# A transformer kernel whose self-attention keys, values and line vectors are copied once by ScalarE and masked by GpSimd, with a 32-column self product and new orders

## The chip, the cores and the metric

The kernel runs on one core of a Trainium2 chip. The metric is the device time of one execution in microseconds (us), given as the median of the runs. Everything is in float32.

## The reference

The input x has 64 batches of 32 tokens with 128 features; the context has 64 batches of 257 tokens. There are two layers, each of three residual blocks: cross attention to the context, causal self attention, and a mixture of 8 experts of which each token uses two. Both attentions have 16 heads of 8 features. Layer 0 adds a mask to the cross attention and a bias from "lines" (Pluecker coordinates) to the self attention. Cut to what matters, with `softmax`, `heads` and the expert sums as usual:

```python
x = x + xattn0(layernorm(x), ctx, mask)
x = x + attn0(layernorm(x))       # plus the lines' bias
x = x + experts0(layernorm(x))
x = x + xattn1(layernorm(x), ctx)
x = x + attn1(layernorm(x))
x = x + experts1(layernorm(x))

def attn0(x):                      # attn1: the same without lines
    q, k, v = heads(x @ Wqkv + bqkv)
    lines = normalize(cross_terms(x @ W1p, x @ W2p))     # 6 per head
    logits = q @ k.T * dh ** -0.5 + (lines @ (lines @ J6.T).T) * scale
    logits = where(causal, -inf, logits)
    return merge(softmax(logits) @ v) @ Wout + bout
```

## The kernel before

The work is cut into 32 jobs: two layers times 16 groups of four batches, so that a job has 4 x 32 = 128 tokens. Job n belongs to layer 0 for n < 16 and to layer 1 above. Jobs run in three streams (n % 3); each stream has its own buffers, whose names end in 0, 1 or 2, and some share their place in the stream's big tile P. The experts of a layer come in parts of several jobs: the tokens are sorted by expert, scattered to DRAM (`rows`) by indirect DMAs of GpSimd, read back in tiles of 128, put through an expert and gathered (`yb`). The last two jobs run all eight experts densely.

Each job is a chain of steps, and each step has a piece on one or several engines: PE does matmuls and transposes, ACT (ScalarE) copies from PSUM and does exponentials, DVE (VectorE) does maxima, sums and normalisations, POOL (GpSimd) builds masked operands and the layer norm's scaling and issues the indirect DMAs, SP issues all other DMAs. What stands in which order on each engine is not written by hand: `build_order` runs a list scheduler in Python over all pieces, with a duration for each (`step_parts`), dependences (`all_tasks`) and priorities (the tables `BONUS`, `WHEN` and some more, which a search has set). Its result is five fixed orders; in the program each engine runs its own in order and waits on semaphores. PE, DVE and ACT share eight PSUM banks, which the same planner hands out.

The steps of the self attention of a job, which the change touches, are these:

- `qk`: two matmuls for queries and keys from the same `xnT`. ACT copies the queries to `qs` with their bias (L1283), and POOL spreads them: a 128x512 product of `qs`, repeated for each of four heads, with a mask of ones and zeros, to `spread` (L1000).
- `kself`: ACT copies the keys four times (L1291), each time scaled by one column of the constant `quad`, which is 1 for one quarter of the partitions and 0 elsewhere, with the bias in `kbias`. The four copies are KS, a quarter of the heads in each.
- `vself`: 16 matmuls of 128x32 with 32 columns each (L1159) put the values of all heads in one bank, and ACT copies four blocks of 32 partitions onto the diagonal blocks of `VB` (L1307), which was cleared once at the start (L942).
- `lines`, `linesN`, `linesU`, `linesT`, `jlines` (layer 0 only): projections, their cross terms and norm (L1015 to L1024 on POOL, with a power at L1024), a transpose, its product with the mask on POOL (L1028), and LK by four scaled copies on ACT (L1298).
- `sscore`: the scores (L1185), 4 matmuls of 128 columns in layer 1 and 8 in layer 0, then mask and maximum on DVE, subtraction on POOL (L1035) and the exponential on ACT (L1318).
- `sptrans`: a transpose on DVE (L1420). `snorm`: row sums, reciprocal and its transpose to `inverse`, all on DVE (L1424, L1426, L1428).
- `spv`: four matmuls of 128x128 with 128 columns (L1194), weights times values. Every head gets products with four heads' values, of which one is wanted.
- `norm` with m = 1: DVE picks the wanted one out of four by a masked sum (L1444 once, L1447 three times) and multiplies by `inverse` (L1454). `norm` with m = 0 does the same for the cross attention (L1441, L1447 three times, L1454).
- `oproj`: one matmul with the output weights (L1146), and DVE adds it to x (L1458).

Between the self attention's pieces the engines run the cross attention of other streams' jobs (scores L1118, maxima L1402 and L1406, exponentials L1269 and L1272, transposes L1125 and their copies L1280, values L1138) and the experts (L1226, L1234).

Of the kernel before, what the change touches and what calls it, by code (L numbers as in the profile page):

```python
# [30 lines left out]
GB = 4  # L31
# [47 lines left out]
for _n, _w in (("ident", 128), ("head_q", 4), ("head_n", 4), ("quad", 4), ("causal0", 32),  # L79
# [23 lines left out]
TILED = {"scores": 1, "pv": 2, "vself": 2}  # L103
# [19 lines left out]
def step_parts(kind, n, m):  # L123
# [4 lines left out]
        "tails": ((PE, .42), (DVE, .45)), "ktail": ((POOL, .17),), "ln": ((DVE, .46), (POOL, .79)), "xpb": ((POOL, .43),),  # L128
        "lnT": ((POOL, .45), (PE, TR + .02), (VACT, .16)), "qproj": ((PE, MM + .03), (VACT, .26)),
        "bq": ((POOL, 1.01),), "scores": ((PE, .56),), "soft": ((DVE, .41 - .075 * l), (VACT, .5 - .04 * l)),  # L130
        "ptrans": ((PE, 4 * TR + .03), (VACT, .47)), "pv": ((PE, .935),),
        "sel": ((DVE, .62), (POOL, .45)), "norm": ((DVE, 1.3),),
# [3 lines left out]
        "linesT": ((PE, TR + .02), (VACT, .16), (POOL, 1.03)), "jlines": ((PE, MM + .02), (VACT, 1.04)),  # L136
        "sscore": ((PE, 4 * MM * (2 - l) + .03), (DVE, 1.3), (POOL, 1.05), (VACT, .53)),
        "snorm": ((DVE, 1.15),), "sptrans": ((DVE, .62),), "spv": ((PE, 4 * MM),), "zero": ((SP, 2.4),),
        "route": ((PE, .16), (DVE, (.8 if l and is_dense(n) else 1.2) + .2 * l), (VACT, .2)), "gates": ((DVE, .75),),
        "sort": ((PE, .8), (DVE, 3.7)), "scat": ((POOL, 1.05),), "gath": ((POOL, 1.05),), "mix": ((DVE, 1.05),),  # L140
# [5 lines left out]
        "tdown": ((PE, 2 * MM * (l + 1) + .03), (DVE, .8 if kind == "tdown" and DENSE[n] else .22)),  # L146
# [19 lines left out]
def all_tasks():  # L166
# [19 lines left out]
    def attention(n):  # L186
# [41 lines left out]
        for m in range(2):  # L228
            add("xpb", n, m, *([("oproj", n, 0, DVE)] if m else x_from + [("bo", 0, 0, DVE)] +
                               ([("oproj", p, 1, DVE)] if again else [])))  # L230
            if m:
# [3 lines left out]
                if l == 0:  # L235
# [5 lines left out]
                add("sscore", n, 0, ("qk", n, 0, POOL), ("kself", n, 0, VACT),  # L241
                    *([] if l else [("linesT", n, 0, POOL), ("jlines", n, 0, VACT)]))
                add("sptrans", n, 0, ("sscore", n, 0, VACT))
                add("snorm", n, 0, ("sscore", n, 0, VACT))
                add("spv", n, 0, ("sptrans", n, 0, DVE), ("vself", n, 0, VACT))
            add("norm", n, m, *([("spv", n, 0, PE), ("snorm", n, 0, DVE)] if m else [("pv", n, PAIRS - 1, PE), ("sel", n, 0, POOL)]))
# [154 lines left out]
def problem():  # L401
# [23 lines left out]
    for k, (kind, n, m, e) in enumerate(names):  # L425
# [6 lines left out]
        elif kind == "kself":  # L432
# [70 lines left out]
STICK = 0.1211  # L503
EAGER, REACH, LAG = 125.0318539, 0.062, -84.3
# [57 lines left out]
def perceiver(nc, x_d, ctx_d, tail_d, mask_d, wsq_d, blob0_d, blob1_d, const_d, bcol_d, brow_d, rows_d, made_d, bias_d, out_d):  # L562
# [10 lines left out]
    with ExitStack() as ctx:  # L573
# [1133 lines left out]
```

## Time and profile before

| | |
|---|---|
| median of 3 runs | 950.37 us (949.94 to 955.55) |
| the profiled execution's own time | 946.36 us |
| its span, from the first to the last instruction | 944.6 us |
| PE busy | 821.4 us, 87% |
| DVE busy | 681.4 us, 72% |
| ACT busy | 683.9 us, 72% |
| POOL busy | 526.3 us, 56% |

The profile is of one execution. Each matmul of float32 stands in the trace as two records, so 512 records of L1159, say, are 256 matmuls. An engine's busy time leaves out waits and the issuing of DMAs by SP; the chain of waits follows the execution back from its last instruction, at each step to what released it.

### The profile page before, as it was taken

What the parts mean: (1) busy time and instruction counts of PE and PEld (TensorE: products, weight loads), DVE (VectorE), ACT (ScalarE), POOL (GpSimd) and SP (SyncE); (2) the same over time, 40 slices, a digit from 0 to 9 for tenths busy, and PEclk for the clock granted to TensorE, in tenths of its full rate; (3) what the DMA queues carried; (4) which work ended last, traced back from release to release, by engine and by line L of the source; (5) the groups of instructions that cost most, each with busy time, mean ns of one, the idle gap of its engine ahead of it and who ended that gap; (6) DMA issues with size and microseconds to landing.
All of it is one profiled execution on the core that took longest, in us unless ns stands there. A gap on an engine that the chain in (4) does not pass through costs nothing.

```text
span 944.6 us, 26105 instructions
## 1 busy us (share of the span) xinstructions
PE 821.4 (87%) x8568; PEld 648.7 (69%) x8568; DVE 681.4 (72%) x2425; ACT 683.9 (72%) x2235; POOL 526.3 (56%) x762
## 2 busy tenths in 40 slices
PE   6977788889788899997878899989887999999898
PEld 4655567657555687776555788766665777888797
DVE  3767577677677587877785787788876877746677
ACT  4974887798769666896686867878788786756242
POOL 6577556655667826268857442267467335256333
PEclk9999899799989999999799999999989999999999
DMA  8753012021041346302022365121141133598787
GB/s 233 245 147 113 24 47 68 5 66 46 31 130 55 116 140 184 101 22 85 20 76 78 91 175 156 48 84 44 44 170 57 44 122 105 154 278 249 231 286 254
DMA packets 73234, 109.19 MB, mean 116 GB/s; under 512 B 9232, under 2 KB 53392, under 8 KB 72976
## 3 DMA queue, kind: packets, MB, share of 16 engines
q1 hardware_dynamic: 69264, 99.67, 35.0%
q0 software_dynamic: 3840, 7.87, 2.8%
q8 instruction: 72, 1.18, 0.5%
q14 instruction: 58, 0.48, 0.2%
HBM read 92.02 MB, written 15.48 MB: 114 GB/s over the span
## 4 chain that ended last, share of the span: by engine, by line
PE 27%; DVE 20%; POOL 19%; ACT 14%; issue 12%; DMA 6%; SPq 1%; POOLq 0%; DVEq 0%; ACTq 0%
POOL rows L1044 5%; DVE heads L1447 4%; PE bank L1226 4%; ACT P L1269 4%; PE bank L1125 4%; PE bank L1234 4%; PE bank L1118 3%; PE bank L1185 3%; ACT PT L1280 2%; POOL lrn L1024 2%; POOL rstd L966 2%; ACT P L1272 2%; PE bank L1138 2%; POOL xn L973 2%; DMA yb<-made,row 2%
## 5 line engine op out<-in xcount | busy, mean ns | idle before, releaser
L1125 PE MATMUL bank<-cst,P 128*128 128x128 f32 x1024 | 163.5, 288 | 13.6 <-ACT P L1269 6.9
L1280 ACT COPY PT<-bank 128x512 f32<-128x512 f32 x256 | 151.1, 597 | 19.8 <-PE bank L1125 17.9
L1125 PEld LDWEIGHTS bank<-cst,P 128*128 128x128 f32 x1024 | 120.6, 148 | 48.4 <-issue 25.1
L1272 ACT ACTIVATE P<-bank,nmax 128x257 f32<-128x257 f32 x256 | 124.5, 493 | 36.5 <-DVE nmax L1406 35.5
L1269 ACT ACTIVATE P<-P,nmax 128x257 f32<-128x257 f32 x256 | 132.5, 524 | 22.7 <-DVE nmax L1402 22.3
L1402 DVE CUSTOM_DVE_ANT_0 P<-bank,maskb 128x257 f32<-128x257 f32 x256 | 111.5, 477 | 21.2 <-PE bank L1118 20.7
L1118 PE MATMUL bank<-KT,spread 32*128 32x257 f32 x1024 | 97.0, 448 | 33.3 <-ACT P L1272 5.9
L1406 DVE TENSOR_REDUCE nmax<-bank 128x1 f32<-128x257 f32 x256 | 96.9, 413 | 19.3 <-PE bank L1118 18.9
L1000 POOL TENSOR_TENSOR spread<-qs,cst 128x512 f32<-128x512 f32 x64 | 66.5, 1042 | 72.3 <-ACT qs L1283 38.1
L1226 PE MATMUL bank<-xgT,blob 128*128 128x128 f32 x704 | 93.0, 278 | 3.5 <-issue 2.7
L1234 PE MATMUL bank<-blob,hT 128*128 128x128 f32 x648 | 91.7, 281 | 3.5 <-DVE hT L1582 2.3
L1226 PEld LDWEIGHTS bank<-xgT,blob 128*128 128x128 f32 x704 | 84.8, 192 | 7.6 <-issue 5.5
L1234 PEld LDWEIGHTS bank<-blob,hT 128*128 128x128 f32 x648 | 79.8, 191 | 11.3 <-issue 7.6
L1054 POOL DMA_INDIRECT yb<-made,row x60 | 59.5, 991 | 43.6 <-DMA made<-yt 17.0
L1118 PEld LDWEIGHTS bank<-KT,spread 32*128 32x128 f32 x1024 | 43.7, 192 | 57.1 <-issue 43.2
L1044 POOL DMA_INDIRECT rows<-xnall,row x60 | 59.6, 993 | 34.7 <-issue 20.3
L992 POOL TENSOR_TENSOR xpb<-xall,bo 128x128 f32<-128x128 f32 x64 | 29.1, 458 | 83.9 <-DVE xall L1458 83.3
L1447 DVE SCALAR_TENSOR_TENSOR heads<-bank,cst,heads 128x128 f32<-128x128 f32 x192 | 67.4, 351 | 6.8
L1138 PE MATMUL bank<-PT,V 128*32 128x128 f32 x2048 | 70.3, 279 | 1.5 <-ACT PT L1280 1.2
L1094 PE MATMUL bank<-wsq,ctxT 128*128 128x128 f32 x512 | 69.3, 282 | 0.4 <-ACT P L1272 0.3
L1087 PE MATMUL bank<-ctxT,wsq 128*128 128x512 f32 x128 | 68.1, 630 | 1.6 <-DMA ctxT<-ctx_in 1.6
L1094 PEld LDWEIGHTS bank<-wsq,ctxT 128*128 128x128 f32 x512 | 63.6, 196 | 7.5 <-issue 6.4
(149 smaller groups left out, 1869.2 us busy)
## 6 DMA issues: line engine op xcount, KB each, us to landing
blob<-blob_in SPq DMA_DIRECT2D x58, 578.0 KB, 5.1
blob<-blob_in SPq DMA_DIRECT2D x46, 384.0 KB, 3.7
ctxT<-ctx_in SPq DMA_DIRECT2D x32, 512.0 KB, 3.6
maskb<-bias SPq DMA_DIRECT2D x52, 129.0 KB, 2.8
xg<-rows SPq DMA_DIRECT2D x88, 64.0 KB, 2.9
made<-yt SPq DMA_DIRECT2D x88, 64.0 KB, 3.4
bias<-hT SPq DMA_DIRECT2D x13, 129.0 KB, 2.6
hT<-mask_in SPq DMA_DIRECT2D x13, 128.5 KB, 2.2
```

The source lines that it names most:

```text
L1044: pool.indirect_dma_start(out=rows_d[p % 2], out_offset=bass.IndirectOffsetOnAxis(ap=row[p][:, k:k + 1], axis=0), in_=xnall[:, g, :], in_o ...
L1094: ins = nc.tensor.matmul(ps[:, k * 128:k * 128 + 128], ctxT[s][:, a:a + 128], w(f"v{l}"), start=True, stop=True)
L1118: nc.tensor.matmul(bank[bank_of[step, g]][:, 0:SK], BQ[s][rows, m, :, :], KT[s][rows, m, :], start=True, stop=True, tile_position=(32 * g, ...
L1125: ins = nc.tensor.transpose(ps[:, k * 128:k * 128 + 128], P[s][:, 2 * m + k // 2, (k % 2) * 128:(k % 2) * 128 + 128], ident)
L1226: ins = nc.tensor.matmul(ps[:, k * 128:k * 128 + 128], blob[q % NW][:, k * 128:k * 128 + 128], tokens, start=True, stop=True)
L1234: ins = nc.tensor.matmul(ps[:, 0:128], hT[:, q % NH, k * 128:k * 128 + 128], blob[q % NW][:, 512 + 128 * k:640 + 128 * k], start=(k == 0), ...
L1269: nc.scalar.activation(P[s][:, m, :], P[s][:, m, :], ACT.Exp, bias=nmax[s][:, m:m + 1], scale=-1.0, accum_out=sums[s][:, m:m + 1]).then_in ...
L1272: nc.scalar.activation(P[s][:, m, :], ps[:, 0:SK], ACT.Exp, bias=nmax[s][:, m:m + 1], accum_out=sums[s][:, m:m + 1]).then_inc(exp_done[s], 1)
L1280: nc.scalar.copy(PT[:, where, m % 2 * 512:m % 2 * 512 + 512], ps[:, :]).then_inc(pt_done[s], 1)
L1402: nc.vector.tensor_tensor_reduce(P[s][:, m, :], ps[:, 0:SK], mbias[s][:, b, :], mscale[s][:, b:b + 1], LOWEST, ALU.add, ALU.min, nmax[s][: ...
L1406: nc.vector.tensor_reduce(nmax[s][:, m:m + 1], ps[:, 0:SK], X, ALU.max, negate=True).then_inc(max_done[s], 1)
L1447: nc.vector.scalar_tensor_tensor(On[s], products[:, :, g, :], own[:, g:g + 1], On[s], ALU.mult, ALU.add).then_inc(on_done[s], 1)
```

## The change

1. `kself`: ACT copies the keys once, with the bias, to `flat[0]` (in the stream's P). POOL has a new piece: one 128x512 product of this copy, repeated four times, with `quad`, to KS.
2. `jlines` (layer 0): ACT copies once to `flat[1]`; a new POOL piece makes LK in the same way.
3. `vself`: ACT copies once, all 128 partitions, to `flat[2]`; a new POOL piece makes `VB`, now 16 blocks of 32 columns, one for each group of heads.
4. `spv`: for each batch and each quarter of the columns one matmul with a 128x32 operand and 32 columns (16), and then four matmuls with the constant `own_ones` and 128 columns, which give the sums of the weights in the same bank.
5. `snorm` is gone. `norm` with m = 1 is a reciprocal of the sums and a product, both from PSUM. The output weights of the self attention lose a permutation on the host.
6. PE waits for the POOL pieces (new semaphores `spread_done`, `spread_line`, `spread_value`) in place of ACT's.
7. The planner's durations are new for these steps and for some others (`lnT` on POOL .45 to .79, `norm` with m = 0 1.3 to 1.83), and so are all tables of priorities, hence the order of everything.

```diff
-        "oproj": ((PE, MM + .05), (DVE, .21)), "qk": ((PE, 2 * MM + .02), (VACT, .26), (POOL, 1.03)), "kself": ((VACT, 1.37),),
-        "vself": ((PE, .32), (VACT, .55)), "lines": ((PE, 3 * MM), (VACT, .38), (POOL, 1.5)),
+        "oproj": ((PE, MM + .05), (DVE, .21)), "qk": ((PE, 2 * MM + .02), (VACT, .26), (POOL, 1.03)), "kself": ((VACT, .26), (POOL, 1.03)),
+        "vself": ((PE, .29), (VACT, .26), (POOL, 1.03)), "lines": ((PE, 3 * MM), (VACT, .38), (POOL, 1.59)),
...
-EAGER, REACH, LAG = 125.0318539, 0.062, -84.3
+EAGER, REACH, LAG = 0.0446394, 0.0699, 84.67
...
-        VB = each("VB", [128, GB, 128])
+        VB = each("VB", [128, U, J, DH])
...
+        sST = [t.rearrange("p (b g) k -> p g b k", g=NGR) for t in sS]
...
-        kbias = sb("kbias", [128, 2, NGR])
+        flat = [[over_weights(s, 2, 128, 1, 512)[:, 0, 128 * k:128 * k + 128] for s in range(STREAMS)] for k in range(3)]
...
+                elif kind == "kself":
+                    pool.wait_ge(q_done[s], at(i, 3, 3))
+                    nc.gpsimd.tensor_tensor(KS[s], flat[0][s].rearrange("p (b k) -> p b k", b=GB).unsqueeze(2).broadcast_to((128, GB, NGR, S)),
+                                            c("quad").unsqueeze(1).unsqueeze(3).broadcast_to((128, GB, NGR, S)),
+                                            ALU.mult).then_inc(spread_done[s], 1)
...
+                elif kind == "vself":
+                    pool.wait_ge(vs_done[s], at(i, 1, 1))
+                    nc.gpsimd.tensor_tensor(VB[s][:, :, :, :], flat[2][s].rearrange("p (u d) -> p u d", u=U).unsqueeze(2).broadcast_to((128, U, J, DH)),
+                                            c("quad").unsqueeze(1).unsqueeze(3).broadcast_to((128, U, J, DH)),
+                                            ALU.mult).then_inc(spread_value[s], 1)
...
                     for b in range(GB):
-                        ins = nc.tensor.matmul(ps[:, 128 * b:128 * b + 128], VB[s][:, b, :], sS[s][:, 4 * b:4 * b + 4, :],
-                                               start=True, stop=True)
+                        for g in range(NGR):
+                            nc.tensor.matmul(ps[32 * g:32 * g + 32, 32 * b:32 * b + 32], VB[s][:, NGR * b + g, :, :],
+                                             sS[s][:, NGR * b + g, :], start=True, stop=True, tile_position=(0, 32 * g))
+                    for g in range(NGR):
+                        ins = nc.tensor.matmul(ps[32 * g:32 * g + 32, 128:256], c("own_ones"), sST[s][:, g, :, :],
+                                               start=True, stop=True, tile_position=(0, 32 * g))
                     ins.then_inc(attn_done[s], 1)
...
-                    for g in range(NGR):
-                        ins = nc.scalar.activation(KS[s][:, :, g, :], ps[:, 128:256].rearrange("p (b k) -> p b k", b=GB),
-                                                   ACT.Identity, bias=kbias[:, l, g:g + 1],
-                                                   scale=c("quad")[:, g:g + 1])
-                    ins.then_inc(q_done[s], 1)
+                    nc.scalar.activation(flat[0][s], ps[:, 128:256], ACT.Identity, bias=bc(f"sk{l}")).then_inc(q_done[s], 1)
...
-                    for j in range(J):
-                        rows = slice(32 * j, 32 * j + 32)
-                        ins = nc.scalar.copy(VB[s][rows, :, rows], ps[rows, 0:128].rearrange("p (b f) -> p b f", b=GB))
-                    ins.then_inc(vs_done[s], 1)
+                    nc.scalar.copy(flat[2][s], ps[:, 0:128]).then_inc(vs_done[s], 1)
...
-                elif kind == "snorm":
...
-                    nc.vector.tensor_reduce(sums[s][:, :], sP[s][:, :, :], X, ALU.add).then_inc(self_sum[s], 1)
...
-                    nc.vector.reciprocal(rsum[s][:, :], sums[s][:, :]).then_inc(self_sum[s], 1)
...
-                    nc.vector.transpose(inverse[s], rsum[s][:, :].unsqueeze(2).broadcast_to((128, U, DH))).then_inc(self_sum[s], 1)
+                elif kind == "norm" and m:
+                    dve.wait_ge(attn_done[s], at(i, 1, 1))
+                    both = bank[bank_of[("spv", n, 0), 0]]
+                    nc.vector.reciprocal(inverse[s], both[:, 128:256].rearrange("p (b s) -> p b s", b=GB)).then_inc(on_done[s], 1)
+                    dve.wait_ge(on_done[s], at(i, 7, 6))
+                    nc.vector.tensor_tensor(On[s], both[:, 0:128].rearrange("p (b s) -> p b s", b=GB), inverse[s],
+                                            ALU.mult).then_inc(on_done[s], 1)
```

The first place is POOL's queue while the first part of the experts is scattered, around job 9 of layer 0 (stream 0). `spread` is the queries spread by the mask, `lrn` the power for the lines, `P0<-P0,cst` a masked operand, DMA rows a scatter. Before:

```order
L1000 TENSOR_TENSOR spread0<-qs0,cst 128x512
L1024 TENSOR_TENSOR lrn0<-lss0,cst 128x16
L1000 TENSOR_TENSOR spread2<-qs2,cst 128x512
L1044 DMA rows0<-xnall,row0 2944x128
L1028 TENSOR_TENSOR P0<-P0,cst 128x512
L1044 DMA rows0<-xnall,row0 2944x128
L979 COPY KT1<-ktail 128x4
L1044 DMA rows0<-xnall,row0 2944x128 x3
L1009 TENSOR_TENSOR heads1<-heads1,vtail 128x128
L1044 DMA rows0<-xnall,row0 2944x128
L1035 TENSOR_TENSOR P0<-P0,nmax0 128x512
L1044 DMA rows0<-xnall,row0 2944x128 x7
```

In the changed kernel, with KS as `P0<-P0,cst` at L1034 and `VB0` at L1046:

```order
L998 TENSOR_TENSOR spread0<-qs0,cst 128x512
L971 TENSOR_SCALAR xnall<-xall,mv2,rstd2 128x128
L1034 TENSOR_TENSOR P0<-P0,cst 128x512
L962 TENSOR_TENSOR veps2<-mv2,cst 128x1
L964 TENSOR_TENSOR rstd2<-veps2,cst 128x1
L1046 TENSOR_TENSOR VB0<-P0,cst 128x512
L971 TENSOR_SCALAR xn2<-xall,mv2,rstd2 128x128
L1013 TENSOR_TENSOR P0<-P0 128x96
L1014 TENSOR_TENSOR P0<-P0 128x96
L1016 TENSOR_TENSOR P0<-P0 128x96
L1018 TENSOR_TENSOR P0<-P0 128x96
L1060 DMA rows0<-xnall,row0 2944x128
```

Before, the queries' product of job 9 is followed by the lines' power and the scatters; now its key and value products stand behind it, ahead of the next scatters, with layer norm pieces of streams 0 and 2 between them, and the lines' cross terms come behind these.

The second place is DVE's queue at the self attention of the same job 9. `heads` holds `inverse` and the result of a norm; ISA rows are maxima of the cross scores. Before, the sums and the transposes:

```order
L1424 TENSOR_REDUCE sums0<-P0 128x16
L1426 RECIPROCAL rsum0<-sums0 128x16
L1428 STREAM_TRANSPOSE heads0<-rsum0 128x128
L1420 STREAM_TRANSPOSE P0<-P0 128x512
L1402 ISA P2,nmax2<-bank6,maskb2 128x257
```

and a few maxima later the norms of job 10's cross attention (heads1) and job 9's self attention (heads0):

```order
L1441 SCALAR_TENSOR_TENSOR heads1<-bank1,cst,heads1 128x128
L1447 SCALAR_TENSOR_TENSOR heads1<-bank1,cst,heads1 128x128 x3
L1454 TENSOR_TENSOR heads1<-heads1 128x128
L1444 TENSOR_SCALAR heads0<-bank2,cst 128x128
L1447 SCALAR_TENSOR_TENSOR heads0<-bank2,cst,heads0 128x128 x3
L1454 TENSOR_TENSOR heads0<-heads0 128x128
```

In the changed kernel the transpose of the weights, the lines of job 10, the self norm of job 9 and the cross norm of job 11:

```order
L1426 STREAM_TRANSPOSE P0<-P0 128x512
L1459 TENSOR_REDUCE lss1<-P1 128x16
L1462 TENSOR_SCALAR lss1<-lss1 128x16
L1431 RECIPROCAL heads0<-bank4 128x128
L1433 TENSOR_TENSOR heads0<-bank4,heads0 128x128
L1443 SCALAR_TENSOR_TENSOR heads2<-bank3,cst,heads2 128x128
L1447 SCALAR_TENSOR_TENSOR heads2<-bank3,cst,heads2 128x128 x3
L1451 TENSOR_TENSOR heads2<-heads2 128x128
L1455 TENSOR_TENSOR xall<-bank6,xpb0 128x128
```

The three rows ahead of the transpose are gone, and the self norm is two rows where it was five, ahead of the cross norm of another stream.

## Rows read from the trace of the kernel before

**Rows 1.** The page's busy time, share of the span and instructions of each engine.

```profile
span 944.6 us, 26105 instructions
PE 821.4 (87%) x8568; PEld 648.7 (69%) x8568; DVE 681.4 (72%) x2425; ACT 683.9 (72%) x2235; POOL 526.3 (56%) x762
```

**Rows 2.** The chain of waits, shares of the span by engine, then by line.

```profile
PE 27%; DVE 20%; POOL 19%; ACT 14%; issue 12%; DMA 6%; SPq 1%; POOLq 0%; DVEq 0%; ACTq 0%
...
by line: issue 12.0%; POOL rows L1044 4.5%; DVE heads L1447 4.3%; PE bank L1226 4.0%; ACT P L1269 3.7%; PE bank L1125 3.6%; PE bank L1234 3.5%; PE bank L1118 2.8%; PE bank L1185 2.7%; ACT PT L1280 2.4%; POOL lrn L1024 2.1%; POOL rstd L966 2
```

**Rows 3.** Busy time by stretch: start:end, length, engines, granted PE clock, DMA.

```profile
240.00:300.00 60.00, 47.51 (x467) 34.67 (x468) 42.95 (x172) 45.22 (x150) 41.38 (x57) 0.91 0.24 73
300.00:360.00 60.00, 54.22 (x594) 44.82 (x592) 44.77 (x161) 40.78 (x135) 36.87 (x58) 1.00 0.43 125
440.00:460.00 20.00, 13.55 (x114) 9.64 (x112) 15.54 (x47) 10.79 (x36) 17.16 (x24) 0.79 0.13 41
```

**Rows 4.** Groups of ScalarE: busy us, mean ns of one, idle before.

```profile
L1291 ACT ACTIVATE P<-bank,kbias,cst 128x128 f32<-128x128 f32 x128 | 48.2, 467 | 0.1
L1307 ACT COPY VB<-bank 32x128 f32<-32x128 f32 x128 | 32.6, 255 | 5.1 <-PE bank L1159 3.7
L1298 ACT ACTIVATE P<-bank,cst 128x128 f32<-128x128 f32 x64 | 18.5, 384 | 2.7 <-PE bank L1174 2.6
L1314 ACT COPY P<-bank 128x128 f32<-128x128 f32 x16 | 4.4, 273 | 1.7 <-PE bank L1169 1.6
L1283 ACT ACTIVATE qs<-bank,bcol 128x128 f32<-128x128 f32 x32 | 11.8, 368 | 2.2 <-PE bank L1151 1.8
```

**Rows 5.** Groups of VectorE.

```profile
L1424 DVE TENSOR_REDUCE sums<-P 128x16 f32<-128x512 f32 x32 | 21.5, 671 | 5.1 <-ACT P L1318 5.1
L1426 DVE RECIPROCAL rsum<-sums 128x16 f32<-128x16 f32 x32 | 8.1, 253 | 1.1
L1428 DVE STREAM_TRANSPOSE heads<-rsum 128x128 f32<-128x128 f32 x32 | 10.0, 312 | 1.1
L1444 DVE TENSOR_SCALAR heads<-bank,cst 128x128 f32<-128x128 f32 x32 | 11.0, 344 | 7.6 <-PE bank L1194 7.3
L1447 DVE SCALAR_TENSOR_TENSOR heads<-bank,cst,heads 128x128 f32<-128x128 f32 x192 | 67.4, 351 | 6.8
L1454 DVE TENSOR_TENSOR heads<-heads 128x128 f32<-128x128 f32 x64 | 21.6, 337 | 6.7
L1458 DVE TENSOR_TENSOR xall<-bank,xpb 128x128 f32<-128x128 f32 x64 | 17.8, 282 | 6.7 <-PE bank L1146 6.4
L1374 DVE TENSOR_SCALAR hT<-hT 128x1 f32<-128x1 f32 x13 | 2.0, 153 | 0.4
```

**Rows 6.** Groups of TensorE matmuls.

```profile
L1194 PE MATMUL bank<-P,VB 128*128 128x128 f32 x256 | 37.6, 293 | 4.3 <-issue 2.7 <-ACT PT L1280 0.7 <-ACT P L1272 0.7
L1159 PE MATMUL bank<-wsq,xnT 128*32 128x32 f32 x1024 | 15.6, 206 | 0.0
L1138 PE MATMUL bank<-PT,V 128*32 128x128 f32 x2048 | 70.3, 279 | 1.5 <-ACT PT L1280 1.2
```

**Rows 7.** Groups of GpSimd.

```profile
L1000 POOL TENSOR_TENSOR spread<-qs,cst 128x512 f32<-128x512 f32 x64 | 66.5, 1042 | 72.3 <-ACT qs L1283 38.1 <-ACT qs L1263 33.6
L942 POOL MEMSET VB<- 128x512 f32 x3 | 1.6, 532 | 0.0
```

**Rows 8.** Waits by total: us, times, longest.

```profile
PE bank L1146 <- DVE heads L1454: 16.2, 29, 1.8
```

**Rows 9.** VectorE and GpSimd in order of time: start, us, instruction.

```profile
629.13 1.59 DVE L1454 TENSOR_TENSOR heads<-heads 128x128 f32<-128x128 f32 x1
629.52 1.05 POOL L1000 TENSOR_TENSOR spread<-qs,cst 128x512 f32<-128x512 f32 x1
```

**Rows 10.** Durations of L1454: min, median and max in ns.

```profile
L1454 DVE TENSOR_TENSOR heads<-heads x64: 291/293/1591, 37.5 to 915.7; 128x128 f32<-128x128 f32 x64
```

More of the change, by code:

```diff
@@ L102 @@
 MM, TR = 0.227, 0.1125
-TILED = {"scores": 1, "pv": 2, "vself": 2}
+TILED = {"scores": 1, "pv": 2, "vself": 2, "spv": 2}
 SWITCH = 0.1
@@ L145, in step_parts @@
                 ((PE, 4 * MM + .03), (relu_on(n, m) if kind == "tup" else DVE, 1.04))),
-        "tdown": ((PE, 2 * MM * (l + 1) + .03), (DVE, .8 if kind == "tdown" and DENSE[n] else .22)),
+        "tdown": ((PE, 2 * MM * (l + 1) + .03), (DVE, .6 if kind == "tdown" and DENSE[n] else .22)),
     }[kind]
@@ L240, in attention @@
                     add("jlines", n, 0, ("linesT", n, 0, VACT))
-                add("sscore", n, 0, ("qk", n, 0, POOL), ("kself", n, 0, VACT),
-                    *([] if l else [("linesT", n, 0, POOL), ("jlines", n, 0, VACT)]))
+                add("sscore", n, 0, ("qk", n, 0, POOL), ("kself", n, 0, POOL),
+                    *([] if l else [("linesT", n, 0, POOL), ("jlines", n, 0, POOL)]))
                 add("sptrans", n, 0, ("sscore", n, 0, VACT))
-                add("snorm", n, 0, ("sscore", n, 0, VACT))
-                add("spv", n, 0, ("sptrans", n, 0, DVE), ("vself", n, 0, VACT))
-            add("norm", n, m, *([("spv", n, 0, PE), ("snorm", n, 0, DVE)] if m else [("pv", n, PAIRS - 1, PE), ("sel", n, 0, POOL)]))
+                add("spv", n, 0, ("sptrans", n, 0, DVE), ("vself", n, 0, POOL))
+            add("norm", n, m, *([("spv", n, 0, PE)] if m else [("pv", n, PAIRS - 1, PE), ("sel", n, 0, POOL)]))
             add("oproj", n, m, ("norm", n, m, DVE), dve=[("xpb", n, m, POOL)])
@@ L431, in problem @@
             frees[k] = number["spv" if m else "pv", n, 0, PE]
-        elif kind == "kself":
+        elif kind == "kself" and e == VACT:
             frees[k] = number["qk", n, 0, PE]
@@ L1439, in _ @@
-                    k = at(i, 10, 5 * m)
-                    if m == 0:
-                        nc.vector.scalar_tensor_tensor(On[s], products[:, :, 0, :], own[:, 0:1], tailp[s], ALU.mult,
-                                                       ALU.add).then_inc(on_done[s], 1)
-                    else:
-                        nc.vector.tensor_scalar(On[s], products[:, :, 0, :], own[:, 0:1], None, ALU.mult).then_inc(on_done[s], 1)
+                    dve.wait_ge(pv_done[s], at(i, PAIRS, PAIRS))
@@ L1445, in _ @@
+                    dve.wait_ge(tail_done[s], at(i, 1, 1))
+                    products = (bank[bank_of[("pv", n, 0), 0]][:, :]
+                                .rearrange("p (b g s) -> p b g s", b=GB, g=NGR))
+                    k = at(i, 7, 0)
+                    nc.vector.scalar_tensor_tensor(On[s], products[:, :, 0, :], own[:, 0:1], tailp[s], ALU.mult,
+                                                   ALU.add).then_inc(on_done[s], 1)
                     for g in range(1, NGR):
```

157 lines of the change are left out of this document (71 added, 86 removed).

## Prediction

> **What bounds the kernel now.** I read the page's busy times first [rows 1]. No engine is full: TensorE (PE) is busy for 821.4 of 944.6 us, ScalarE (ACT) and VectorE (DVE) for 72%, GpSimd (POOL) for 56%. The chain of waits comes next [rows 2]: it runs through all four, PE 27%, DVE 20%, POOL 19%, ACT 14%. So the end is set by three streams of jobs that hand work from engine to engine, and a microsecond saved on one engine moves the end by a part of itself only. I take that part from the two views together, as the engine's share of the chain over its busy time: PE 255.0 / 821.4 = 0.31, DVE 188.9 / 681.4 = 0.28, ACT 132.2 / 683.9 = 0.19, POOL 179.5 / 526.3 = 0.34. These are averages, so I look at stretches [rows 3]. Between 300 and 360 us, with experts, PE is busy for 54.2 of 60 us at the full granted clock (1.00, 2.4 GHz). Between 240 and 300, in layer 0, it is busy for 47.5, with the clock at 0.91 in the mean (part of it at 1.2 GHz), and POOL for 41.4. Between 440 and 460 POOL is busy for 17.2 of 20 us and PE for 13.6 at 0.79: there POOL is the limit. The change puts work on that engine and takes it off the others, which is the whole question.
>
> **ScalarE.** Removed are the copies L1291, L1307 and L1298: 48.2 + 32.6 + 18.5 = 99.3 us [rows 4]. Added are 32 copies with bias of 128x128 (as L1283, 0.368), and 32 + 16 plain ones (as L1314, 0.273): 11.8 + 13.1 = 24.9 us. Net -74.4 us. ACT stands idle for only 0.1 us ahead of the 128 L1291: they come in a row with work queued behind them, so what goes is made up by exponentials and copies of other streams. At 0.19 it is worth -14.4 us.
>
> **VectorE.** `snorm` goes: L1424, L1426, L1428, 21.5 + 8.1 + 10.0 = 39.6 us [rows 5]. The self norm had L1444 (11.0), 96 of L1447 (33.7) and 32 of L1454 (10.8): 55.5 us. It gets a product like L1458, 32 x 0.282 = 9.0 us, and a reciprocal of 128x128 from PSUM that the trace does not show. The nearest row is L1426, 16 elements in 0.253 us. Below, it can cost no less than that. If each element costs as in a product (L1458 against the one element of L1374: 129 ns for 127, 1.0 ns each), it is 0.253 + 112 x 0.001 = 0.37 us. If all that L1426 has above L1374's 0.153 us were spent per element (6.3 ns), it is 0.153 + 128 x 0.0063 = 0.95 us. I take 0.37, as elements at 1 ns are what the other DVE rows show: 11.8 us. Net -39.6 - 55.5 + 9.0 + 11.8 = -74.3 us. At 0.28 that is -20.6 us. But L1447 has a share of its own in the chain, 4.3% or 40.6 us of its 67.4 busy [rows 2, 5], which is 0.60, and PE waits 16.2 us for the last step of norms [rows 8]. With 0.60 for the norm (-55.5 + 20.8 = -34.7 us, -20.9) and 0.28 for `snorm` (-11.0) the term is -31.8 us.
>
> On the reciprocal I set row against rule. The Trainium skill (VectorE: DVE Perf Modes, "First, the fixed hardware budget") says that it runs as an iterative divide with a repeat count of 8. By that rule the long end, 0.95 us, would be the price; L1426 allows either, so it is a rival below.
>
> **TensorE.** The four matmuls L1194 of a job take 37.6 us in all, 1.17 us a job [rows 6]. The 16 small ones that replace them have the form of L1159 (128x32 operand, 32 columns), 15.6 us for 32 jobs. The four with 128 columns are a quarter of a step of L1138, whose 1024 matmuls make 64 steps in 70.3 us: 1.10 / 4 = 0.27 us, 8.8 us for 32 jobs. Sum 24.4, net -13.2 us, at 0.31 -4.1 us. The ends: 15.6 if the sums are hidden (-22 us busy), and 5/4 of 37.6 = 47 if narrow ones save nothing (+9.4). I take the middle since both rows are of the same tile shape. The granted clock I leave as it is.
>
> **GpSimd.** Added are 32 KS, 32 VB and 16 LK products of 128x512, the form of L1000, 1.042 us: 80 x 1.042 = 83.4 us [rows 7]; the clearing of VB (1.6 us) goes. Net +81.8 us, 526 to 608 us, 64% of the span. At 0.34 that costs +27.9 us. The LK and KS pieces are like L1000 in shape; VB is in runs of 8, which no row has: below it is no cheaper than writing alone (L942, 0.532), above I allow 2.08 us, which would add 33 us of POOL and 11 us of span.
>
> **What moves and what the new waits hold up.** In place one of the orders, POOL at job 9 now has the key and value products behind the queries' product, each waiting for an ACT copy, and behind them stand layer norm pieces of streams 0 and 2, the lines of job 9 and the scatters. A late copy on ACT would delay all of these. The path of one job changes little: before, the scores waited for 4 x 0.467 = 1.87 us of ACT while POOL spread the queries (1.04); now for one copy and two POOL pieces, 0.37 + 2 x 1.04 = 2.4. In layer 0 the lines' keys lose 3 of 4 L1298 (1.15 us) and gain 1.04. The values gain 1.04 - 0.75 = 0.3 us but are early. Behind `spv` the norm shrinks from 0.34 + 3 x 0.35 + 0.34 = 1.73 us to 0.65. Place two shows this: two rows for five, and the cross norm of another stream right behind. So the latency of a job goes down by about half a microsecond, and the sum is one of queues. The planner's other new durations and the redrawn order I cost at nothing: the jobs and the parts of the experts follow each other as before. If that is false it may go either way by some microseconds.
>
> **The sum.** By the averages: -14.4 - 20.6 - 4.1 + 27.9 = -11.2 us. With the norm at its own share: -14.4 - 31.8 - 4.1 + 27.9 = -22.4 us. I take -16, in between, since L1447's share also comes from cross norms, where more waits. The profiled execution took 946.4 us, 1.8 above its span, so this gives 930.4; the median of the runs is 4.0 us above that execution (950.4), and the forecast is 934.4 us. Its own range, with both sums and the small ends of the unknown costs, is 926 to 941.
>
> **Rivals.**
> 1. The relief counts more. ACT queues are full where L1291 stands (idle 0.1 us), and a layer 0 stretch has PE idle for 12.5 of 60 us [rows 3]. If ACT's share is 0.39 in place of 0.19, another -14.4 us: 920 us. Against it: POOL is as full in the same stretches.
> 2. The reciprocal is slow, 0.95 us: 0.58 x 32 = 18.6 us more on DVE, at 0.28 to 0.60 +5 to +11 us: 942 us. For it stands the 0.253 us for 16 elements, 0.1 above one element's.
> 3. POOL becomes the bound in layer 0 (the slower side). There it gets 48 of the 80 products, 50 us, 3.1 us a job, on top of 41.4 of 60 us between 240 and 300, and of 17.2 of 20 between 440 and 460, where scatters, gathers and the lines' power queue. If each of these 50 us moved the end in full, in place of 0.34, it would add 33 us: 967 us. It cancels the gain where layer 0's share passes 0.34 + 16/50 = 0.66, and makes the kernel slower by over 1% from 0.85. Against it: outside such stretches POOL waits a lot, 72.3 us ahead of L1000 alone [rows 7].
> 4. GpSimd holds VectorE up. L1454 takes 0.293 us in the median and 1.591 once [rows 10]; that once, from 629.13, a POOL product ran from 629.52 to 630.57, and L1454 ended 0.15 us after it [rows 9]. Its inputs both lie in SBUF. If each of the 80 new products held DVE up for half its length, 80 x 0.52 = 42 us, at 0.28 +11.6: 946 us. Against it: the mean over all 64 is only 0.044 us above the median, and 32 of these exposed instructions go, as the new norm reads PSUM. The Trainium skill (GPSIMD Engine Reference, Specifications) has it that GpSimd shares its SBUF interfaces with VectorE and contends with instructions that have two SBUF inputs; by that rule, the trace agrees with its 1.59 us.
>
> **How the numbers follow.** Chances: the forecast 0.47, rival 1 0.19, rival 2 0.13, rival 3 0.15, rival 4 0.06. A change of 1%, 9.5 us, is about what a measurement of this kernel can tell from none: faster lies below 940.9 and slower above 959.9. Of the forecast 0.38 is faster and 0.09 within; rival 1 is faster; rival 2 straddles the bound, 0.04 and 0.09; rival 4 is within; of rival 3, 0.12 is slower and 0.03 within. That makes 0.61, 0.27 and 0.12. The range of 915 to 960 takes in rivals 1, 2 and 4 and the weaker half of 3, and leaves out less than 2 in 10.
>
> **What would show it.** ACT should fall to about 610 us busy, DVE to 607, PE to 808, POOL rise to 608. The reciprocal's mean tells 0.37 from 0.95 at once. The new POOL products should have a mean of 1.04 us. If POOL is the bound, its share of the chain rises well above 19% + 3%, and the layer 0 stretches grow longer while those from 540 us on shrink. If rival 4 holds, the means of DVE instructions with two SBUF inputs move away from their medians. The forecast is wrong in its basis if the busy times come out as said and the span does not go down: then the average shares say nothing on this change, and the waits of PE before L1146 and the scores will show what took the place.

## The result and the profile after

The changed kernel takes 918.6 us in the median of four runs (914.5 to 920.3), against 950.2 us before (four runs, 947.2 to 955.6): a ratio of 0.9655, with a 95% interval of 0.9599 to 0.9712. The forecast was 934.4 us, a gain of 1.7%; the gain is 3.5%, inside the stated range but twice the forecast. The profiled execution took 917.1 us.

The page's busy times, which answer to [rows 1], and the chain of waits by engine, which answers to [rows 2]:

```profile
span 915.3 us, 27761 instructions
...
PE 800.1 (87%) x9592; PEld 628.2 (69%) x9592; DVE 639.1 (70%) x2233; ACT 611.0 (67%) x1995; POOL 605.1 (66%) x837
...
PE 41%; DVE 18%; POOL 16%; issue 10%; ACT 8%; DMA 6%; SPq 0%; POOLq 0%; DVEq 0%; ACTq 0%
```

The busy times moved as the terms of the sum said for ACT (611, said 610) and POOL (605, said 608). DVE is at 639 where 607 was said: 18.6 of the 32 us are the reciprocal, and most of the rest lies in small instructions with both inputs in SBUF, which took longer than before (rival 4 below). PE is at 800 where 808 was said. The chain did not do what was feared: POOL has 79 us more to do and a smaller share of the chain (16%, was 19%), PE has a larger one (41%, was 27%).

Groups of lines, which answer to [rows 4 to 7] (busy us, mean ns of one, idle before):

```profile
L1034 POOL TENSOR_TENSOR P<-P,cst 128x512 f32<-128x512 f32 x32 | 33.3, 1040 | 0.0
L1046 POOL TENSOR_TENSOR VB<-P,cst 128x512 f32<-128x512 f32 x32 | 33.3, 1039 | 1.8 <-ACT P L1314 1.6
L1431 DVE RECIPROCAL heads<-bank 128x128 f32<-128x128 f32 x32 | 30.4, 951 | 9.5 <-PE bank L1214 9.5
L1433 DVE TENSOR_TENSOR heads<-bank,heads 128x128 f32<-128x128 f32 x32 | 9.3, 292 | 1.1
L1211 PE MATMUL bank<-P,VB 128*32 128x32 f32 x1024 | 15.2, 202 | 10.3 <-issue 9.0 <-ACT P L1292 0.6 <-DVE P L1426 0.3
L1214 PE MATMUL bank<-P,cst 128*32 128x128 f32 x256 | 15.1, 293 | 0.0
```

The POOL products cost what L1000 did, the one in runs of 8 too. The reciprocal took 951 ns, the long end of its bounds. The 16 small matmuls took 15.2 us, as taken from L1159. The 15.1 us of the four for the sums must not be added to them, since the two groups overlap: a group's busy time counts every moment in which one of its own matmuls runs. The timeline of one job (start, us, instruction) shows it:

```profile
99.70 0.43 PE L1211 MATMUL bank<-P,VB 128*32 128x32 f32 x29
99.95 0.28 PE L1214 MATMUL bank<-P,cst 128*32 128x128 f32 x1
99.95 0.21 PE L1211 MATMUL bank<-P,VB 128*32 128x32 f32 x3
99.98 0.43 PE L1214 MATMUL bank<-P,cst 128*32 128x128 f32 x7
```

All 40 records together run from 99.70 to 100.41, 0.71 us. It is 0.71 to 0.73 us in 29 of the 32 jobs and 1.01 to 1.09 in the other three, 24.0 us in all, where 24.4 was said and where the four matmuls of before took 37.6 [rows 6]. The 10.3 us of idle time ahead of L1211 are mostly one gap of 7.5 us in front of its first job, for which the profile shows no wait; `both_undone`, below, has one of 7.3 us in the same place, so it comes with the new order, and its cause stays open.

Busy time by stretch, before and after (start:end, length, then PE, PEld, DVE, ACT, POOL, granted PE clock, DMA):

```profile
60.00:300.00 240.00, 195.89 (x1995) 142.42 (x1996) 169.45 (x662) 184.32 (x593) 149.95 (x217) 0.91 0.21 63
```

```profile
60.00:300.00 240.00, 191.98 (x2426) 142.00 (x2425) 155.36 (x605) 165.14 (x522) 185.38 (x254) 0.95 0.23 69
440.00:460.00 20.00, 16.56 (x222) 12.22 (x221) 10.23 (x28) 11.80 (x38) 18.96 (x25) 0.93 0.14 39
```

In the first lies the worry of rival 3: layer 0 has POOL busy for 185 of 240 us, 35 more, yet this part of the work is not slower. Where POOL was nearly full, 440 to 460 us [rows 3], it is fuller still (19.0 of 20), and PE works 16.6 us there in place of 13.6, with the granted clock at 0.93 in place of 0.79. (The stretches begin and end at the same times in both runs, but the changed kernel is 10 to 24 us further on in its work there, as the next lines show.) Three milestones, the first and last of the two-step product of layer 0's experts and the dense experts at the end (min/median/max in ns, first and last start), before and after:

```profile
L1578 DVE TENSOR_TENSOR hT<-hT,bank x46: 420/420/422, 322.0 to 616.9; 128x256 f32<-128x256 f32 x46
L1599 DVE SCALAR_TENSOR_TENSOR xall<-yt,gates,xall x16: 351/352/353, 911.0 to 942.2; 128x128 f32<-128x128 f32 x16
```

```profile
L1575 DVE TENSOR_TENSOR hT<-hT,bank x46: 420/420/423, 312.5 to 593.2; 128x256 f32<-128x256 f32 x46
L1596 DVE SCALAR_TENSOR_TENSOR xall<-yt,gates,xall x16: 350/352/354, 877.7 to 913.0; 128x128 f32<-128x128 f32 x16
```

The changed kernel is 9.5 us ahead at the first expert tile of layer 0, 23.7 at the last and 33.3 at the first dense one: the gain is spread over the whole run.

### The profile page after: what moved, and what is told of

It is laid out like the page before. It is cut to its first block, busy times and chain, and to the rows that moved or that the text cites. A ratio compares the mean times of both kernels' runs of the same rounds, so it can differ in the third digit from the quotient of the medians.

```text
span 915.3 us, 27761 instructions
## 1 busy us (share of the span) xinstructions
PE 800.1 (87%) x9592; PEld 628.2 (69%) x9592; DVE 639.1 (70%) x2233; ACT 611.0 (67%) x1995; POOL 605.1 (66%) x837
## 4 chain that ended last, share of the span: by engine, by line
PE 41%; DVE 18%; POOL 16%; issue 10%; ACT 8%; DMA 6%; SPq 0%; POOLq 0%; DVEq 0%; ACTq 0%
PE bank L1246 6%; PE bank L1141 6%; PE bank L1254 5%; PE bank L1134 4%; POOL rows L1060 4%; PE bank L1201 4%; DMA yb<-made,row 3%; PE bank L1154 3%; DVE P L1408 3%; PE bank L1103 3%; PE bank L1110 2%; ACT P L1289 2%; DVE heads L1431 2%; ACT PT L1300 2%; POOL rstd L964 2%
## 5 line engine op out<-in xcount | busy, mean ns | idle before, releaser
L1141 PE MATMUL bank<-cst,P 128*128 128x128 f32 x1024 | 155.5, 283 | 10.6 <-ACT P L1292 5.5
L1300 ACT COPY PT<-bank 128x512 f32<-128x512 f32 x256 | 148.6, 594 | 21.6 <-PE bank L1141 20.0
L1141 PEld LDWEIGHTS bank<-cst,P 128*128 128x128 f32 x1024 | 114.9, 143 | 49.0 <-issue 29.4
L1134 PE MATMUL bank<-KT,spread 32*128 32x257 f32 x1024 | 93.9, 436 | 15.2 <-ACT PT L1300 5.1
L1154 PE MATMUL bank<-PT,V 128*32 128x128 f32 x2048 | 72.8, 284 | 5.2 <-ACT PT L1300 4.5
L1154 PEld LDWEIGHTS bank<-PT,V 128*32 128x32 f32 x2048 | 55.0, 113 | 20.1 <-ACT PT L1300 10.2
```

Of the source, the lines that this page charges most:

```text
L1134: nc.tensor.matmul(bank[bank_of[step, g]][:, 0:SK], BQ[s][rows, m, :, :], KT[s][rows, m, :], start=True, stop=True, tile_position=(32 * g, ...
L1141: ins = nc.tensor.transpose(ps[:, k * 128:k * 128 + 128], P[s][:, 2 * m + k // 2, (k % 2) * 128:(k % 2) * 128 + 128], ident)
L1154: ins = nc.tensor.matmul(ps[32 * g:32 * g + 32, 128 * b:128 * b + 128], V[s][:, 2 * b + k, 32 * g:32 * g + 32], PTH[:, place_of[n, b][0], ...
L1300: nc.scalar.copy(PT[:, where, m % 2 * 512:m % 2 * 512 + 512], ps[:, :]).then_inc(pt_done[s], 1)
```

## The experiments

All ratios are to the kernel before, run beside it on the same chip, with their 95% interval. Different experiments ran on different chips, on which the kernel before took 945 to 950 us; so where two runs are compared, the ratios count, and a difference "by the ratios" is their difference times 947 us. Letters name theories: A, the average shares of the prediction; B, ACT was tight and POOL has slack; C, the new order brought the gain; the others stand with their runs.

**In the order of the changed kernel, one half undone, or both.** The planner's orders are kept; only what the pieces emit is changed. `act_masks`:

```diff
-                    nc.scalar.activation(flat[0][s], ps[:, 128:256], ACT.Identity, bias=bc(f"sk{l}")).then_inc(q_done[s], 1)
+                    for g in range(NGR):      # likewise LK and VB; no GpSimd products
+                        ins = nc.scalar.activation(KS[s][:, :, g, :], ..., bias=kbias[:, l, g:g + 1], scale=c("quad")[:, g:g + 1])
```

> The changed kernel in its own order, but ScalarE makes KS, LK and VB itself with four copies each, as before, and the 80 new GpSimd products are gone. Theory A (average shares): ScalarE gains 74 us of work at about 0.15, +11 us, and GpSimd loses 83 us at 0.34, -28 us: about 902 us. Theory B (the ScalarE queue was the tight one and GpSimd has slack): +12 to +25 us, 930 to 943 us. Theory C (the new order brought the gain): within 8 us of 918.6.

`old_norm` (the four 128x128 matmuls, row sums right behind `sptrans`, five-step norm):

```diff
-                    nc.vector.reciprocal(inverse[s], both[:, 128:256]...)
-                    nc.vector.tensor_tensor(On[s], both[:, 0:128]..., inverse[s], ALU.mult)
+                    # L1424 to L1428 of before, then L1444, three L1447, L1454
```

> The changed kernel in its own order, with the self product of four 128x128 matmuls, the row sums, their reciprocal and transpose, and the five-step norm of before. VectorE gets back about 55 us of work (the reciprocal took 951 ns), TensorE about 7 us. Theory A: 55 x 0.28 + 7 x 0.31 = +17 us, 936 us. Theory B: the norm lies on the path of every stream, 0.6 for the norm: +22 to +30 us, 941 to 949 us. Theory C: under 8 us, below 927 us.

`both_undone` is the two edits together, which leaves the instructions of before in the new order.

> The instructions of before (four ScalarE copies, old self product, old norm) in the order of the changed kernel. What it lacks to 950 us is what the new order and its durations are worth by themselves. Theories A and B: 943 to 955 us, since the order follows the same plan. Theory C: 930 us or less.

Measured: `act_masks` 950.1 us (1.006, 1.002 to 1.010), `old_norm` 962.9 us (1.021, 1.013 to 1.030), `both_undone` 991.4 us (1.050, 1.042 to 1.058). The first is against A and C; it goes B's way, but 7 us beyond B's range. The second is 14 us worse than even B allowed. The third fits no theory as put: the old instructions are 5% slower in the new order than in their own (47 us by the ratios). Its five orders are those of the changed kernel piece by piece; only the three steps of `snorm`, which the new plan has no place for, stand right behind `sptrans` in it and in `old_norm`, so a part of the loss may be theirs. The chain of `act_masks` shows what the copies do there:

```profile
PE 35%; ACT 29%; DVE 13%; issue 10%; POOL 7%; DMA 5%; SPq 1%; POOLq 0%; DVEq 0%; ACTq 0%
```

ACT has 29% of the chain in place of 8%, for 74 us more of work (684.6 busy, 611.0 in the changed kernel). In `old_norm`, PE waits 39.9 us for the last step of norms, where it waited 10.6 + 7.0 in the changed kernel:

```profile
PE bank L1162 <- DVE heads L1455: 39.9, 37, 2.2
```

```profile
PE bank L1162 <- DVE heads L1433: 10.6, 20, 1.5
...
PE bank L1162 <- DVE heads L1451: 7.0, 10, 1.4
```

**The new instructions with the old tables.** `old_tables` swaps back STICK, EAGER, REACH, LAG, BONUS, WHEN, WHEN_PART and LAG_TILE.

> The changed kernel's instructions and durations, with the priority tables of before in the planner (the three new GpSimd pieces have no entry in the bonus table). Theories A and B: 918 to 930 us, the untuned tables cost a little. Theory C: 935 us or more.

Measured: 963.4 us (1.020, 1.013 to 1.028). Theory C's number came, and 45 us (52 by the ratios) lie between two orders of the same instructions. The old tables were searched for other pieces and durations and have no entry for the three new GpSimd pieces, so this is an untuned order, not a fair rival of the new one.

**In the order of before, each part alone.** These keep the planner and tables of before. `o_act` issues one copy for each group of four and leaves out three quarters of KS, LK and VB:

```diff
-                    for g in range(NGR):
+                    for g in range(1):
                         ins = nc.scalar.activation(KS[s][:, :, g, :], ...
```

> The kernel before in its own order, with one copy of 128x128 by ScalarE in place of each group of four (KS, LK, VB), so that ScalarE has 74 us less work and GpSimd nothing more; it leaves out three quarters of KS, LK and VB. Theory A (average shares): 74 x 0.19 = -14 us, about 935 us. Theory B (the ScalarE queue was the tight one): -25 to -35 us, 915 to 925 us. Theory D (an order is tuned to its durations, relief alone turns into waits): less than 8 us, above 941 us.

> The order of before, ScalarE's four copies as before, but the new self product with its sums and the new norm; the separate row sums are gone. VectorE has 55 us less, TensorE 7 us. Theory A: -17 us, 932 us. Theory B, the mirror of what undoing it cost: -30 to -44 us, 905 to 920 us. Theory D: under 8 us, above 941 us.

> The order of before with only the copies changed: ScalarE copies once, and GpSimd has the 80 new products, put behind the queries' product and the lines' product in its order; old self product and norm. Theory A: -14 + 28 = +14 us, 963 us. Theory B (GpSimd has slack): -15 to -30 us, 918 to 933 us. Theory D: the 80 products push others back, 965 us or more.

> All instructions of the changed kernel in the order of before, with the 80 new products put in by rule as in the run above. Theory A, with the reciprocal at its measured 951 ns: -14 - 15 - 2 + 28 = -3 us, 946 us. Theory B: 905 to 925 us, no more than 8 us from the changed kernel, so that the new order is worth little. Theory D: 950 us or more, so that only the order drawn for the new instructions brings their gain.

The 80 products of the last two were put in by rule:

```diff
+    for step in orders[POOL]:
+        pool.append(step)
+        if kind == "qk": pool += [("kself", n, 0), ("vself", n, 0)]
+        if kind == "linesT": pool.append(("jlines", n, 0))
```

Measured: `o_act` 937.9 us (0.992, 0.989 to 0.994), `o_norm` 933.6 us (0.987, 0.982 to 0.992), `o_shift` 999.5 us (1.056, 1.050 to 1.063), `o_all` 984.5 us (1.041, 1.033 to 1.050). Relief in a fixed order is worth less than theory A says: -8 us for 63 us of ACT (A said 14, D under 8), -12 us for 46 us of DVE and 9 of PE (A said 17, D under 8). The exchange costs 54 us, far over A's 14. So the full set of new instructions, in the old order, loses 39 us; D is right on this run and on `o_shift`. The waits of PE that grow most in `o_shift` are those for the layer norm's transposes behind POOL's scaling (L973 before, L981 here), 21.8 + 13.7 us where they were 11.3 + 6.2, and for the lines (L1195 here), 14.2 us where 1.4 stood. Before, then `o_shift`:

```profile
PE bank L1104 <- POOL xn L973: 11.3, 24, 1.2
PE bank L1104 <- POOL xnall L973: 6.2, 9, 2.7
```

```profile
PE bank L1130 <- POOL xn L981: 21.8, 26, 2.8
PE bank L1195 <- DVE lp L1481: 14.2, 8, 2.7
PE bank L1130 <- POOL xnall L981: 13.7, 11, 3.3
```

The granted clock falls along with them: between 60 and 300 us it is 0.85 in `o_shift` where it was 0.91, and over the whole run PE is busy for 838.7 us with the same matmuls that took 821.4 before:

```profile
60.00:300.00 240.00, 189.38 (x1822) 140.65 (x1822) 157.04 (x603) 143.51 (x449) 154.64 (x219) 0.85 0.19 54
```

**Doses.** `o_pool` and `n_pool` add 80 GpSimd instructions of 1.02 and 1.03 us, whose results nobody waits for, to the kernel before and to the changed one; `n_copy` puts a plain copy in the reciprocal's place, so it leaves out the division:

```diff
+                for _ in range({"qk": 2, "linesT": 1}.get(kind, 0)):     # n_pool: kself, vself, jlines 1 each
+                    nc.gpsimd.tensor_tensor(spare[:, :], c("ones")[:, 0:4], c("mhalf").broadcast_to((128, 4)), ALU.pow)
...
-                    nc.vector.reciprocal(inverse[s], both[:, 128:256]...
+                    nc.vector.tensor_copy(inverse[s], both[:, 128:256]...
```

> The kernel before with 80 more GpSimd instructions of about 1.04 us (a power of 128x4 into a spare tile), two ahead of the queries' product of each self attention and one ahead of each lines' product. Theory A: +28 us, 974 us. Theory B: under 15 us, below 962 us. Theory E: +45 us or more, above 992 us, which with the -8 us of the lighter ScalarE would account for the 1000 us of the exchange in the old order.

> The changed kernel with 80 more GpSimd instructions of about 1.04 us each (a power of 128x4 into a spare tile), one ahead of each KS, VB and LK product. Theory A: 83 x 0.23 to 0.34 = +19 to +28 us, 938 to 947 us. Theory B (GpSimd has slack): under 15 us, below 934 us. Theory E (each late piece holds up its whole queue): +45 us or more, above 963 us.

> The changed kernel with a plain copy from PSUM in place of the 128x128 reciprocal of the self norm (it leaves out the division). About 0.28 us in place of 0.95, so VectorE has 21 us less. Theory A (average shares, 0.26 to 0.6): -6 to -13 us, 906 to 913 us. Theory E (an instruction that takes longer than the planner assumed throws the whole order off, here 0.95 for a step planned at 0.5 in all): -20 us or more, below 899 us. Theory D (relief alone turns into waits): above 914 us.

Measured: `o_pool` 984.3 us (1.040, 1.033 to 1.046), `n_pool` 971.4 us (1.026, 1.022 to 1.031), `n_copy` 910.4 us (0.962, 0.958 to 0.966). For a microsecond on POOL that is 0.46 of the end in the kernel before (0.040 x 946 / 81.7) and, from 0.9655, 0.70 in the changed one: 57 us for 82.4. POOL has no slack in either order, against B; E's 45 us came in the changed kernel alone. In `o_pool` PE waits for the same scaling pieces as in `o_shift` (21.8 and 9.8 us) and is busy for 835.0 us. The added instructions of `n_pool`, and the copy in the reciprocal's place:

```profile
L955 POOL TENSOR_TENSOR spare<-cst 128x4 f32<-128x4 f32 x80 | 82.4, 1030 | 0.1
```

```profile
L1431 DVE COPY heads<-bank 128x128 f32<-128x128 f32 x32 | 9.1, 285 | 8.6 <-PE bank L1214 8.6
```

The slow reciprocal, 21 us of DVE, costs the changed kernel about 3.5 us by the ratios (0.9618 against 0.9655, intervals overlapping), 0.17 a microsecond. The time itself, 910.4 us, lies in A's range, but the kernel before was faster beside it too; the ratio is nearer to D, which said less than 5 us. E, that one under-planned instruction upsets the order, is refuted here.

**Equal search.** What are the instructions worth once each set has an order of its own? For these runs the tables were searched anew, by annealing (random changes of the tables, of which the helpful ones and at first some others are kept) on the end time that the planner itself computes, with measured durations in `step_parts` (`norm` with m = 1 at 1.2 for the new, 1.8 for the old, `vself` on ScalarE at 1.03). `s_uncal` keeps the old durations. The searches were not equal in every respect: all runs with the exchange have EAGER at 0.0446 and all without it at 125.03, each as in the kernel that it comes from, and in `s_shift` the row sums are tied to `sptrans` (1.76 us in the plan), while `s_before` could place them freely.

```diff
-        "vself": ((PE, .32), (VACT, .55)), ...  "norm": ((DVE, 1.3),)
+        "vself": ((PE, .29), (VACT, 1.03)), ... "norm": ((DVE, 1.8 if m else 1.83),)     # s_before
```

> All instructions of before. Only the planner differs: its durations are those of the changed kernel for the shared steps and the measured ones for the old steps (vself on ScalarE 1.03 in place of .55, norm with m = 1 1.8 in place of 1.3), and its priority tables come from a new search with these durations. Theory F (half or more of the gain is better durations and a new search, not the instructions): 930 us or less. Theory G (the new instructions, planned for, bring it): above 938 us, within 1% of before.

> All instructions of the changed kernel. Only the planner differs: the self norm has its measured duration of 1.2 us in place of .5, and the priority tables come from the same kind and length of search as in the run above. Its distance to that run is what the instructions are worth at equal search. Theory F: within 10 us of it. Theory G: 20 us or more below it. By the run with the plain copy, and if durations matter as they seem to, it should lie below the changed kernel, at 890 to 912 us.

> Planned and searched like the two runs before it, with measured durations. Instructions: the new self product with its sums and the new norm, but ScalarE's four copies as before and none of the 80 new GpSimd products. The instructions together were worth 27 us (924.5 to 897.4). Theory H (the norm does it, the exchange of ScalarE copies for GpSimd products is worth nothing or costs): 887 to 900 us. Theory I (both halves bring about equal parts): 905 to 914 us. Theory J (the exchange does it): 917 us or more.

> The same search, with the exchange alone: one ScalarE copy and the GpSimd products, but the old self product, row sums and five-step norm. Theory H: 918 us or more, up to 15 us above 924. Theory I: 905 to 914 us. Theory J: 895 to 904 us.

> All instructions and all planned durations of before, only the priority tables from the same search as in the other runs. Tells what the search gives without corrected durations. Theory K (the durations are what counts): 940 us or more. Theory L (the longer search counts): 930 us or less, near the 924 of the run with corrected durations.

> The instructions of s_norm with the priority tables of a second, independent search of the same length. It shows how much of a time is the luck of one search. If the luck is small: 870 to 885 us. If it is as large as the differences between the instruction sets: 890 us or more, and then the order of s_norm, s_after and s_shift can't be read as one of instructions.

> The instructions of s_after with tables that were searched on from those of s_after for two more such lengths. If the search of s_after was simply unlucky against s_norm: below 885 us. If the exchange of copies for GpSimd products costs once the norm is short: 888 to 900 us.

| instructions | time, us | ratio | interval |
|---|---|---|---|
| before (`s_before`) | 924.5 | 0.974 | 0.970 to 0.978 |
| before, old durations (`s_uncal`) | 923.0 | 0.976 | 0.973 to 0.978 |
| exchange alone (`s_shift`) | 907.4 | 0.959 | 0.955 to 0.963 |
| norm alone (`s_norm`) | 876.3 | 0.929 | 0.926 to 0.933 |
| norm alone, second search (`s_norm_b`) | 882.6 | 0.932 | 0.930 to 0.935 |
| both, as in the change (`s_after`) | 897.4 | 0.947 | 0.942 to 0.952 |
| both, searched on (`s_after_b`) | 900.2 | 0.953 | 0.949 to 0.958 |

Four things follow.

1. The instructions of before gain 2.5% from a search alone (theory F's number), and corrected durations add nothing that shows (K is refuted, L holds).
2. The change's instructions are worth 20 to 25 us at equal search (0.974 to 0.953 or 0.947), which is G's number: both the search and the instructions count.
3. The norm alone is worth 40 to 42 us, more than any theory had said. The exchange is worth 14 us alone (I's number; H's 918 us was too high) but costs 17 to 20 us beside the new norm.
4. The luck of a search is 3 to 6 us between two tables of one set. Two tables are few: the norm's worth and the exchange's cost beside it are well above this luck, the exchange's 14 us alone stand on one search each.

`s_norm` beats both kernels of this case. Its page, and that of `s_after` below it:

```profile
span 872.2 us, 27929 instructions
...
PE 788.8 (90%) x9592; PEld 621.3 (71%) x9592; DVE 632.1 (72%) x2233; ACT 679.3 (78%) x2235; POOL 527.3 (60%) x762
...
PE 46%; ACT 14%; DVE 14%; POOL 12%; issue 10%; DMA 4%; SPq 1%; POOLq 0%; DVEq 0%; ACTq 0%
```

```profile
span 895.9 us, 27761 instructions
...
PE 798.4 (89%) x9592; PEld 628.2 (70%) x9592; DVE 642.5 (72%) x2233; ACT 611.8 (68%) x1995; POOL 604.1 (67%) x837
...
PE 40%; POOL 18%; DVE 13%; issue 12%; ACT 8%; DMA 7%; SPq 1%; POOLq 0%; DVEq 0%; ACTq 0%
```

`s_norm` gives ACT 68 us more than `s_after` and POOL 77 us less, and is 17 us faster by the ratios. So beside the new norm, with an order made for each, the work is cheaper on ACT than on POOL. What in the order makes the difference, no run tells.

## Why the prediction was off

- **The step that failed** is "The planner's other new durations and the redrawn order I cost at nothing". The same new instructions take 984.5 us in the old order and 918.6 in the new: 66 us (72 by the ratios), four times the sum of -16. Shown by `o_all` and, the other way round, by `both_undone`; `s_uncal` beside `s_before` shows that it is the order and not the durations as such. The reason given was that the jobs and the experts' parts follow each other as before. They do, but for jobs 17 and 18, and it says nothing, since the orders differ in how single pieces interleave: of the 1278 pairs of neighbours among TensorE's 1279 planned pieces, 199 are still neighbours in the new order. Which of the moved pieces bring the gain stays open.
- **The sum itself, for a fixed order.** ACT: -14.4 said, -8 measured for 63 us (`o_act`). Norm and self product: -25 to -36 said, -12 measured (`o_norm`); with the reciprocal at 951 ns the average shares give -17. POOL's load: +28 said, +38 measured (`o_pool`), 0.46 in place of 0.34 a microsecond. The exchange as a whole: +14 said, +54 measured, 24 us more than its two loads (-8 + 38); what else lies in it, the new waits or the place in the order given by rule, was not separated. Added up, the change in the old order would have been slower, as `o_all` is. Forecast and outcome had the same sign by luck: by way of the term that was left out.
- **L1447's own share.** The choice of 0.60 for the norm, by its share of the chain, was not borne out in the old order, but at equal search the norm and its self product are worth 40 to 42 us, more than the 36 that it gave for norm, `snorm` and self product together. The chain of one order measures that order, not the instruction.
- **Rival 1** (920 us) has the measured time but not its mechanism: in the order of before, one copy in place of four brought 8 us, 0.12 a microsecond and not 0.39. Only in the new order is ACT tight (29% of the chain in `act_masks`).
- **Rival 2**: the reciprocal's long end was right, 951 ns, min 923. The Trainium skill's rule (VectorE: DVE Perf Modes, "First, the fixed hardware budget") of an iterative divide agrees with this row and should have been followed. Its price was small, about 3.5 us and not 5 to 11.
- **Rival 3**: POOL's load is dear, 0.46 and 0.70 a microsecond, and in the old order the exchange did make the kernel slower. The new order fills POOL and still feeds PE.
- **Rival 4**: GpSimd still holds VectorE up. The cross norm's last step, L1451, has a median of 293 ns and a longest of 1820, 32 x (423 - 293) ns = 4.2 us in all, against 2.8 us over 64 before [rows 10]. Smaller instructions on SBUF show more of it (min/median/max in ns), and the longest one ran beside three POOL products in a row and ended 0.03 us after the third:

```profile
L1604 DVE SCALAR_TENSOR_TENSOR share<-cst,tanh_gap x30: 180/212/2779, 418.6 to 907.5; 128x2 f32<-128x2 f32 x30
...
634.56 2.78 DVE L1604 SCALAR_TENSOR_TENSOR share<-cst,tanh_gap 128x2 f32<-128x2 f32 x1
...
634.28 1.05 POOL L998 TENSOR_TENSOR spread<-qs,cst 128x512 f32<-128x512 f32 x1
635.28 1.05 POOL L1034 TENSOR_TENSOR P<-P,cst 128x512 f32<-128x512 f32 x1
636.27 1.04 POOL L1046 TENSOR_TENSOR VB<-P,cst 128x512 f32<-128x512 f32 x1
```

  Beyond the forecast and the slow reciprocal VectorE has 13 us (639 - 607 - 19), of which L1604 has 4.4 (11.6 us where its line took 7.2), L1451 2.8 and L1492 2.4. At the average share of 0.28, 13 us are an estimated 4 us of the end. The mechanism is there, and it is small.
- **PE**: the self product went as said, 37.6 to 24.0 us, -13.6 with -13.2 said. PE's other 8 us are not fewer matmuls but shorter ones, most of them in layer 0, where the granted clock is 0.95 in the mean and was 0.91: the transposes L1125 (L1141 after) took 47.99 us for 295 records there and now 43.76 for 300 (0.163 and 0.146 us a record), while from 600 to 860 us, at 0.98 and 0.97, they took 0.160 and 0.161. The prediction left the clock as it was; it moved with the order.

## What to carry to other kernels

When a change comes with a new order from a search, its time is that of instructions and search together: put each set of instructions in both orders, and search each set equally, before either is credited. Shares of the chain told within a factor of two what relief is worth in the order that they were read from (8 us for 14 said, 12 for 17), and too little of what added work costs on an engine whose queue others wait for (38 for 28, and 54 for 14 with the exchange). A part of a change may gain alone and lose beside the other: here, once each has a searched order, the shorter norm without the exchange is 2% faster than with it. And busy times of two groups of matmuls may be added only when the timeline shows that they do not overlap.

## What was not expected of the hardware

A VectorE reciprocal from PSUM takes 951 ns for 128x128 where a copy in its place takes 285: (951 - 285) / 128 = 5.2 ns more an element. A VectorE instruction on SBUF of 128x2, 0.21 us in the median, was held up once through a whole row of three GpSimd products, for 2.78 us.
